# A two-layer graph network on one core: layer 0 with 32-column matmuls, and three pieces of work on GpSimd

## The chip, the cores and the metric

One core of a Trainium2 chip runs the whole program. The metric is the device time of one execution in microseconds (us); lower is better. The change is in the first of four phases, the edge phase of layer 0.

## The reference, cut to what matters

There are 50,000 nodes with 160 features (64 scalars and 32 vectors of 3) and 25,000 edges sorted by destination. Layer 0 makes a message for each edge from the features of its source, sums the messages at the nodes, and multiplies the sum with the node's own features by full bilinear forms:

```python
def _tp(x0, x1, y0, y1, w000, w011, w101, w110):
    out0 = (einsum('eu,ev,uvw->ew', x0, y0, w000) + INV_SQRT3 * einsum('euk,evk,uvw->ew', x1, y1, w110)) / sqrt(fan0)
    out1 = (einsum('eu,evk,uvw->ewk', x0, y1, w011) + einsum('euk,ev,uvw->ewk', x1, y0, w101)) / sqrt(fan1)
m0, m1 = _tp(xj0, xj1, e0, e1, wm000, wm011, wm101, wm110)
agg = segment_sum(_merge(m0 + d0, m1 + d1), row, num_segments=N)
u0, u1 = _tp(x0, x1, a0, a1, wu000, wu011, wu101, wu110)     # x: node features, a: agg
x = _layernorm(x + (node_features + _merge(u0 + ud0, u1 + ud1)))
```

The form is linear in the aggregate, so the kernel applies it to each edge's message and sums the results at the nodes. Layer 1 is a lighter network of the same kind.

## The kernel before

The edges go in 50 **blocks** of 500 (`W`; four tiles of 125). `layer0_edges` writes the program of each engine by hand, and semaphores hold the engines to each other. Every engine walks the same list of 36 **slots** a block, in order: 8 z slots, 16 x0 slots and 12 x1 slots. Slots 0, 9, 18 and 27 (and 4, 13, 22, 31) are the z slots; groups g of the z slots run 0 to 7.

- **VectorE** (`multiply`, L765) makes one product a slot. An x0 slot multiplies two replicated rows of x0 (`sx0`, loaded by SyncE's queue from a copy in memory, a ring of four) by `a0P`, a copy of a0 in PSUM (L794). An x1 slot does the same from a PSUM bank (`ring`) and `a1T`. A z slot is two multiplications of 1500 columns into `pz` (L777), of which there are two buffers, so that z of group g waits until TensorE has used the sums of group g-2. It also writes the low half of two operands (`input_low`, L763) and, in three steps behind slots 21 to 23 (`rows_of`, L796 to L809), the row indices of the block's scatter.
- **TensorE** fills the ring (`fill`: z from weights 128 wide, L663; x1 by spreading rows, 64 wide, L671), contracts the products (`contract`: `w_dir`, 64 wide in two column halves, L684; `sel_w`, 32 wide in three column groups, L692), does 16 jobs for the next block (`prep`: transposes L591, replication L617, messages L621 to L626), and sums the block before in four steps (`sums`, L643 to L649). `W_AT`, `SEL_AT`, `FILL_AT`, `SUM_AT` and `PREP_AT` say in which slot each stands; the jobs and the sums share one bank, `small`, which ScalarE must empty before the next.
- **ScalarE** copies every job's bank (L965), makes the high half of each operand (`part_0`, L972, at slot 3: it waits for the rows that GpSimd gathers), copies the sums (L1012), scales edge features and counts duplicates (`count`, slot 17).
- **GpSimd** adds the two halves of a z product (`z_sums`, three adds of 500 columns, L512), splits x (L475, L479), multiplies edge features (L485), finds duplicates (L491, behind group 3), and behind groups 4 to 7 issues one indirect scatter of the block before (L501) and two indirect gathers of the block after next (L463, L465) each. A scatter waits for the landing of the one before; so do the sums of group 0 of the next block.

An f32 matmul shows as two in the trace, one for each of two passes.

Of the kernel before, what the change touches and what calls it, by code (L numbers as in the profile page):

```python
# [60 lines left out]

OP_END, _n = [], 0
for _s in SLOTS:
    _n += 2 if _s[0] == "z" else 1
    OP_END.append(_n - 1)
# [88 lines left out]
def layer0_edges(nc, tools, x, x0_d, upd, agg, upd_r, agg_r, src_v, dst_v, ea4_v, ea3_v, srcT, unitT, N, NB, RN,  # L154
# [50 lines left out]
    move = sb("move", [128, T])  # L205
    row = sb("row", [128, 2, T], I32)
# [89 lines left out]
    pool_done = sem("pool_done")  # L296
    in_high = sem("in_high")
# [20 lines left out]
    def made(b, o):  # L318
        return (b + 1) * NO + o + 1

# [37 lines left out]
    def _(sp):  # L358
# [40 lines left out]
        def main(b, q, more=True, more2=True, zeros={}):  # L399
# [4 lines left out]
            for s in range(NX0):  # L404
                hold(sp, op_done, made(b, OP_END[X0_SLOTS[s]]))
# [54 lines left out]
    def _(pool):  # L460
# [32 lines left out]

        def scatter(b, q, t):
            if t == 0:
                pool.wait_ge(zeroed, n_zeroed)
                hold(pool, rows_made, b * 3 + 6)
# [15 lines left out]

        def main(b, q, before=True, more=True, more2=True):

            n, r = b + 1, 1 - q
            for g in range(GROUPS):
                z_sums(b, g)
                if more and g == 0:
                    split_x(n, r)  # L520
# [3 lines left out]
                if g == 3:  # L524
                    duplicates(b, q)
                if more2 and g == 4:
# [28 lines left out]
        pool.sem_inc(rows_made, 3)  # L555
# [23 lines left out]
    def _(pe):  # L579
        HALVES = (slice(0, 64), slice(64, 128))  # L580
        SPLIT = ((0, 64), (64, P))
# [11 lines left out]

        def prep(b, q, j, first=False):
# [5 lines left out]
            if j == J_X0:  # L600
                hold(pe, gat[q], gathered(b, q))
                m = turn(bk, lambda t: xs[0:P, t, 0:M0], M0, ident)
            elif J_STK <= j < J_STK + 3:
                hold(pe, op_steps, b * 3 + 2)
                m = turn(bk, lambda t: parts[0:P, t, j - J_STK, :, :].rearrange("p a u -> p (a u)"), V3, identb, True)
# [7 lines left out]
            elif J_X1 <= j < J_X1 + 3:  # L613
                k = j - J_X1
                hold(pe, job_done, job_no(b, J_STK + 2) + 1)
                for c in HALVES:
                    m = pe.matmul(bk[c, 0:W], sel_rep[:, c], stk[:, q, k, :], start=True, stop=True)  # L617
            elif j == J_A0:
                hold(pe, job_done, job_no(b, J_S) + 1)
                for c in HALVES:  # L620
                    pe.matmul(bk[c, 0:W], msg_a[:, c], xeT[:, 0, :], start=True, stop=False)  # L621
                for c in HALVES:
                    m = pe.matmul(bk[c, 0:W], msg_s[:, c], xpeT[:, :], start=False, stop=True)
            else:
                for c in HALVES:
# [26 lines left out]
        def fill(b, q, j):  # L652
# [22 lines left out]
        def contract(b, u):  # L675
            c = COLUMN[u]
            at = slice(64 * c, 64 * c + 64)
            if UNITS[u][3] == "w":
                n, of, i, h = UNITS[u][4:8]
                if h == 0:  # L680
                    pe.wait_ge(op_done, made(b, OP_END[UNITS[u][2]]))
# [14 lines left out]
        def main(b, q, before=True, more=True):  # L696
            for j in range(NSLOT):
# [4 lines left out]
                for n in range(J_X1):  # L702
# [8 lines left out]
                for n in range(J_X1, NPREP):  # L711
                    if more and PREP_AT[n] == j:
# [45 lines left out]
    def _(dve):  # L758
# [6 lines left out]
        def multiply(b, q, j):  # L765
            def free(slots, n):
# [29 lines left out]
        def rows_of(b, q, step, first):  # L796
            at, n = ds(b * T, T), b * 3 + 3
            if step == 0:
                dve.wait_ge(cnt_ready, b * T + 2 * T)
                dve.scalar_tensor_tensor(out=move[0:P, :], in0=cnt[0:P, :], scalar=1.0, in1=gap[0:P, at],  # L800
                                         op0=ALU.min, op1=ALU.mult).then_inc(rows_made, 1)
            elif step == 1:
                dve.wait_ge(rows_made, n + 1)
                dve.tensor_tensor(row_all[0:P, at], move[0:P, :], idx_all[0:P, at], ALU.add).then_inc(rows_made, 1)
            else:
                if not first:
# [1354 lines left out]
```

## Time and profile before

| | |
|---|---|
| Time, median of 3 runs | 5068.29 us (5061.83 to 5074.54) |
| The profiled execution | 5070.88 us, span 5068.9 us |
| TensorE matmul busy | 4514.9 us (89%) x25848 |
| VectorE busy | 4144.2 us (82%) x6126 |
| GpSimd busy | 3514.3 us (69%) x2815 |
| ScalarE busy | 2075.1 us (41%) x5258 |
| Layer 0's edge phase | about the first 3350 us; 2 phases of nodes and layer 1's edges follow |

Read it by stage: the shares of the whole span mix four phases with different limits. The blocks of layer 0 repeat every 65 us or so, so one block, followed around from an event to the same event of the next, shows what each waits for. Idle time of an engine costs something only if it lies on that round.

### The profile page before, as it was taken

Reading aid. Unit: us, or ns where it says so; the run is one execution under the profiler, and the core shown is the slowest. Engines: PE = TensorE matmul, PEld = TensorE weight load, DVE = VectorE, ACT = ScalarE, POOL = GpSimd, SP = SyncE. Lnnn points to the kernel's source line nnn. Section 1 sums busy time; section 2 is a strip of 40 time slices with the busy share of each in tenths; the row PEclk is TensorE's granted clock in tenths of the full one; section 3 lists DMA queues with packets and bytes.
Section 4 is the critical chain, followed back from the end, with each engine's and each line's share of the span. In section 5 each row is a group of like instructions: output and inputs, shape, how many; then the busy total and the mean of one; then the engine's idle time right before and its main releaser. Section 6 shows DMA issues by size and latency. Waiting matters only on the chain. (4 is left out here: it accounts for less than half of the span.)

```text
span 5068.9 us, 98711 instructions
## 1 busy us (share of the span) xinstructions
PE 4514.9 (89%) x25848; PEld 2269.4 (45%) x25848; DVE 4144.2 (82%) x6126; ACT 2075.1 (41%) x5258; POOL 3514.3 (69%) x2815
## 2 busy tenths in 40 slices
PE   1889999999999998999999999988989999996887
PEld 0333333333333333333333333335756777664665
DVE  2889999999999998999999999976875666664887
ACT  1333333333333333333333333325654444443666
POOL 2578777777787777777777787760006888885666
PEclk9999999999999999999999999999999999998999
DMA  5966677676776676666676777748985666665987
GB/s 144 301 153 154 163 162 157 163 162 154 165 158 158 158 158 152 162 157 159 157 154 155 163 158 160 164 119 249 287 242 92 106 106 106 106 106 126 249 248 209
DMA packets 601078, 836.51 MB, mean 165 GB/s; under 512 B 233571, under 2 KB 526123, under 8 KB 601001
## 3 DMA queue, kind: packets, MB, share of 16 engines
q1 hardware_dynamic: 378920, 748.25, 58.0%
q0 software_dynamic: 214400, 84.80, 12.4%
q10 hardware_dynamic: 7680, 2.54, 0.2%
q8 instruction: 34, 0.56, 0.0%
q14 instruction: 44, 0.35, 0.0%
HBM read 656.29 MB, written 177.06 MB: 164 GB/s over the span
## 5 line engine op out<-in xcount | busy, mean ns | idle before, releaser
L512 POOL TENSOR_TENSOR pz<-pz 128x500 f32<-128x500 f32 x1200 | 1470.3, 1255 | 529.6 <-DVE pz L777 418.5
L684 PE MATMUL acc<-px,w_dir 128*64 128x500 f32 x5600 | 1337.5, 591 | 8.5 <-DVE px L794 8.3
L794 DVE TENSOR_TENSOR px<-sx,a0P 128x1000 f32<-128x1000 f32 x800 | 947.4, 1184 | 24.0 <-DMA sx<-x_rows 19.1
L777 DVE TENSOR_TENSOR pz<-ring,a1T 128x1500 f32<-128x1500 f32 x400 | 686.2, 1716 | 243.0 <-PE acc L692 229.5
L794 DVE TENSOR_TENSOR px<-ring,a1T 128x1000 f32<-128x1000 f32 x600 | 714.7, 1191 | 3.2 <-PE ring L671 1.5
L777 DVE TENSOR_TENSOR pz<-ring,x1T 128x1500 f32<-128x1500 f32 x400 | 683.4, 1709 | 0.0
L684 PEld LDWEIGHTS acc<-px,w_dir 128*64 128x64 f32 x5600 | 391.6, 138 | 524.1 <-issue 432.0
L1526 POOL DMA_INDIRECT xg<-x,idst x200 | 253.6, 1268 | 451.5 <-DMA ef<-in_edge_attr_dram 358.5
L501 POOL DMA_INDIRECT upd<-osum,row x200 | 404.6, 2023 | 142.4 <-issue 87.5
L692 PE MATMUL acc<-pz,sel_w 128*32 128x500 f32 x2400 | 460.6, 630 | 11.0 <-POOL pz L512 11.0
L1535 POOL DMA_INDIRECT agg<-osum,row x200 | 411.0, 2055 | 78.0 <-issue 56.7
L671 PE MATMUL ring<-stk,sel_x 96*64 96x500 bf16 x2400 | 378.8, 394 | 21.6 <-DVE px L794 16.6
L663 PE MATMUL ring<-x0hl,w 128*128 128x500 f32 x800 | 289.2, 443 | 5.7 <-DVE pz L777 3.5
L463 POOL DMA_INDIRECT xs<-in_x_dram,isrc x200 | 249.3, 1246 | 64.5 <-issue 55.3
L465 POOL DMA_INDIRECT xd<-in_x_dram,idst x200 | 242.7, 1214 | 60.9 <-issue 60.9
L1184 PE MATMUL sbank<-w_skip,nT 128*125 128x192 f32 (+2 forms) x1200 | 226.8, 346 | 49.1 <-ACT nT L1192 44.1
L671 PEld LDWEIGHTS ring<-stk,sel_x 96*64 96x64 bf16 x2400 | 113.9, 111 | 317.5 <-issue 213.3
L663 PE MATMUL ring<-a0hl,w 128*128 128x500 f32 x800 | 246.5, 390 | 0.0
L663 PEld LDWEIGHTS ring<-x0hl,w 128*128 128x128 f32 x800 | 119.6, 189 | 267.5 <-issue 101.9
L965 ACT ACTIVATE xeT<-small 128x500 f32<-128x500 f32 x200 | 117.4, 587 | 281.5 <-PE small L591 281.5
L1966 ACT ACTIVATE ob<-z,offz,rsz 125x160 f32<-125x160 f32 x400 | 175.5, 509 | 134.8 <-DVE offz L2046 134.8
L965 ACT ACTIVATE a1T<-small 128x500 f32<-128x500 f32 x150 | 88.1, 587 | 341.7 <-PE small L626 341.7
(216 smaller groups left out, 7856.6 us busy)
## 6 DMA issues: line engine op xcount, KB each, us to landing
sx<-x_rows SPq DMA_DIRECT2D x1600, 250.0 KB
agg<-zero SPq DMA_DIRECT2D x50, 672.0 KB
al<-agg SPq DMA_DIRECT2D x50, 672.0 KB
shT<-unit_by_tile SPq DMA_DIRECT2D x150, 187.5 KB, 4.1
upd<-zero SPq DMA_DIRECT2D x20, 1400.0 KB
xn<-in_x_dram SPq DMA_DIRECT2D x50, 560.0 KB
un<-upd SPq DMA_DIRECT2D x50, 560.0 KB
x<-x1n SPq DMA_DIRECT2D x50, 560.0 KB
```

The source lines that it names most:

```text
L463: pool.indirect_dma_start(xs[0:P, t, :], None, x, bass.IndirectOffsetOnAxis(ap=isrc[0:P, q, t:t + 1], axis=0)).then_inc(gat[q], 16)
L465: pool.indirect_dma_start(xd[0:P, t, :], None, x, bass.IndirectOffsetOnAxis(ap=idst[0:P, q, t:t + 1], axis=0)).then_inc(gat[q], 16)
L501: pool.indirect_dma_start(upd, bass.IndirectOffsetOnAxis(ap=row[0:P, q, t:t + 1], axis=0), osum[0:P, t, :], None, compute_op=ALU.add).then ...
L512: pool.tensor_tensor(p[:, k, :], p[:, k, :], p[:, 3 + k, :], ALU.add).then_inc(pool_done, 1)
L663: m = pe.matmul(to[:, i, 0:W], wt[:, part, 4 * g:4 * g + 4, :].rearrange("u w v -> u (w v)"), hl[:, q, :], start=(part == 0), stop=(part = ...
L671: m = pe.matmul(to[64 * h:64 * h + 64, i, 0:W], sel[:, at + 64 * h:at + 64 * h + 64], of, start=True, stop=True)
L684: m = pe.matmul(acc0[at, 0:W], w_dir[:, n, :], (px0 if of == "x0" else px1)[:, i, h, :], start=(u in OPENS), stop=(u in CLOSES))
L692: m = pe.matmul(acc1[at, 0:W], sel_w[:, row:row + 32], pz[:, g % 2, k, :], start=(u in OPENS), stop=(u in CLOSES))
L777: dve.tensor_tensor(p[:, 3 * i:3 * i + 3, :], of[:, i, 0:W].unsqueeze(1).to_broadcast([128, 3, W]), by[:, q, :, :], ALU.mult).then_inc(op_ ...
L794: dve.tensor_tensor(to, of, by, ALU.mult).then_inc(op_done, 1)
L1526: pool.indirect_dma_start(xg[0:P, q, t, :], None, x1, at).then_inc(gat[q], 16)
L1535: pool.indirect_dma_start(agg, bass.IndirectOffsetOnAxis(ap=row[0:P, q, t:t + 1], axis=0), osum[0:P, q, t, :], None, compute_op=ALU.add).t ...
```

## The change

Four things change in layer 0's edge phase.

1. **32-column quarters.** Contractions of `w_dir`, spreads of x1, replications, messages and sums go as matmuls of at most 32 columns in four column groups, where they were 64 wide in two halves. The jobs that transpose x0 and the three parts of x1 become matmuls against the identity in quarters; the jobs 4 to 8 (`WHOLE_JOBS`) keep their transposes. Walking the list of slots, TensorE changes its column width (128, 64, 32) 39 times a block before and 22 times after.
2. **Two x0 products on GpSimd.** Slots 12 and 21 are skipped by VectorE; GpSimd makes them behind the z sums of groups 1 and 3, from `a0T` in SBUF. Those who wait for these products wait for `pool_x0`.
3. **Rows on GpSimd.** `rows_of` leaves VectorE and becomes five small operations of GpSimd behind the z sums of group 4, ahead of the first scatter and gathers.
4. **Other places in the list.** Sums at slots 4, 7, 10, 12 (3, 7, 9, 12 before), z contractions one slot earlier, and some jobs moved by one slot.

```diff
+POOL_X0 = [12, 21]
+POOL_X0_AFTER = [1, 3]
...
-W_AT = {1: 4, 2: 3, 3: 5, 5: 9, 6: 9, 7: 9, 8: 9}
-W_SPLIT = {7: 1, 8: 1}
-SEL_AT = {0: (8, 8, 8), 4: (11, 11, 11)}
+W_AT = {1: 4, 2: 3, 3: 5, 5: 9, 6: 9, 7: 10, 8: 9}
+W_SPLIT = {}
+SEL_AT = {0: (7, 7, 7), 4: (10, 10, 10)}
...
-SUM_AT = [3, 7, 9, 12]
-PREP_AT = [13, 15, 16, 18, 19, 20, 21, 22, 23, 24, 26, 27, 28, 30, 32, 34]
-LOW_AT = [13, 30]
-
-ROW_AT = [21, 22, 23]
+SUM_AT = [4, 7, 10, 12]
+PREP_AT = [13, 15, 16, 18, 19, 19, 20, 22, 23, 24, 25, 26, 28, 30, 32, 34]
+LOW_AT = [14, 30]
+
+WHOLE_JOBS = [4, 5, 6, 7, 8]
...
             for s in range(NX0):
-                hold(sp, op_done, made(b, OP_END[X0_SLOTS[s]]))
+                wait_products(sp, b, X0_SLOTS[s])
+                sp.sem_inc(PASSED[0], 1)
...
+        def rows_of(b, q):
+            n = b * 5 + 5
+            hold(pool, cnt_ready, b * T + 2 * T)
+            pool.tensor_scalar(later_[0:P, :], cnt[0:P, :], 1.0, None, ALU.min).then_inc(rows_made, 1)
+            hold(pool, rows_made, n + 1)
+            pool.tensor_tensor(move[0:P, :], later_[0:P, :], gap[0:P, ds(b * T, T)], ALU.mult).then_inc(rows_made, 1)
+            hold(pool, rows_made, n + 2)
+            pool.tensor_tensor(rowf[0:P, :], move[0:P, :], idx_all[0:P, ds(b * T, T)], ALU.add).then_inc(rows_made, 1)
+            hold(pool, rows_made, n + 3)
+            pool.tensor_copy(row_all[0:P, ds(b * T, T)], rowf[0:P, :]).then_inc(rows_made, 1)
+            pool.tensor_copy(row[0:P, q, :], rowf[0:P, :]).then_inc(rows_made, 1)
...
+        def product(b, j):
+            s = X0_SLOTS.index(j)
+            last = used(b, LAST_UNIT[X0_SLOTS[s - RX0]])
+            hold(pool, unit_done, last if s >= RX0 else last - NU)
+            hold(pool, job_done, job_no(b, J_A0) + 1)
+            hold(pool, ld_x0[s % RX0], (b * (NX0 // RX0) + s // RX0 + 1) * 32)
+            pool.tensor_tensor(px0[:, X0_RING[j], :, :], sx0[:, s % RX0, :, :],
+                               a0T[:, :].unsqueeze(1).to_broadcast([128, 2, W]), ALU.mult).then_inc(pool_x0, 1)
+
         def main(b, q, before=True, more=True, more2=True):
 
             n, r = b + 1, 1 - q
             for g in range(GROUPS):
                 z_sums(b, g)
+                if g in POOL_X0_AFTER:
+                    product(b, POOL_X0[POOL_X0_AFTER.index(g)])
...
                 if g == 3:
                     duplicates(b, q)
+                if g == 4:
+                    rows_of(b, q)
...
-        HALVES = (slice(0, 64), slice(64, 128))
-        SPLIT = ((0, 64), (64, P))
+        QUARTERS = tuple(slice(32 * c, 32 * c + 32) for c in range(4))
+        SPLIT = ((0, 32), (32, 64), (64, 96), (96, P))
...
+        def turn_quarters(bank_, srcs, K, ops):
+
+            for t in range(T):
+                for lo in range(0, K, 32):
+                    m = pe.matmul(bank_[lo:lo + 32, t * P:(t + 1) * P], srcs(t)[:, lo:lo + 32], ops[0:P, 0:P], start=True, stop=True)
+            return m
...
-                for h in range(2):
-                    m = pe.matmul(to[64 * h:64 * h + 64, i, 0:W], sel[:, at + 64 * h:at + 64 * h + 64], of,
+                for h in range(4):
+                    m = pe.matmul(to[32 * h:32 * h + 32, i, 0:W], sel[:, at + 32 * h:at + 32 * h + 32], of,
                                   start=True, stop=True)
...
-                m = pe.matmul(acc0[at, 0:W], w_dir[:, n, :], (px0 if of == "x0" else px1)[:, i, h, :],
-                              start=(u in OPENS), stop=(u in CLOSES))
+                for r in range(2):
+                    m = pe.matmul(acc0[64 * c + 32 * r:64 * c + 32 * r + 32, 0:W], w_dir[:, n, 32 * r:32 * r + 32],
+                                  (px0 if of == "x0" else px1)[:, i, h, :], start=(u in OPENS), stop=(u in CLOSES))
...
-                for n in range(J_X1):
+                for n in WHOLE_JOBS:
                     if more and PREP_AT[n] == j:
                         prep(b + 1, 1 - q, n)
...
         def multiply(b, q, j):
+            if j in POOL_X0:
+                return
...
                 if not first:
                     act.wait_ge(a0_ready, b)
+                    act.wait_ge(pool_x0, (b + 1) * len(POOL_X0))
                 to, of = a0T[:, :], bk[:, 0:W]
```

## Rows read from the trace of the kernel before

**Rows 1.** Windows: stretch, busy us of PE, PEld, DVE, ACT, POOL; PEclk, DMA, GB/s.

```profile
1527.60:1530.90 3.30, 3.30 (x23) 1.05 (x20) 0.55 (x1) 3.02 (x10) 3.30 (x4) 0.50 0.60 159
...
1200.00:2800.00 1600.00, 1487.72 (x8600) 597.06 (x8597) 1476.60 (x1202) 602.83 (x1538) 1253.12 (x980) 0.97 0.69 158
```

**Rows 2.** Groups by line, 1200 to 2800 us: busy us, mean ns | idle before.

```profile
L512 POOL TENSOR_TENSOR pz<-pz 128x500 f32<-128x500 f32 x591 | 724.2, 1255 | 238.6 <-DVE pz L777 175.1 <-DMA upd<-osum,row 33.6 <-DVE px L794 28.1
...
L501 POOL DMA_INDIRECT upd<-osum,row x97 | 196.5, 2026 | 46.3 <-issue 27.8 <-DMA upd<-osum,row 17.9 <-DVE pz L777 0.4
```

**Rows 3.** Waits, 1200 to 2800 us: total us, times, longest us.

```profile
ACT parts L972 <- DMA xd<-in_x_dram,idst: 148.1, 25, 7.6
...
DVE pz L777 <- PE acc L692: 113.4, 78, 5.8
...
PE small L643 <- ACT accs L1012: 59.0, 20, 3.6
```

**Rows 4.** Timeline of ScalarE: start us, length us, what, [idle before <-releaser].

```profile
1525.93 0.72 ACT L972 ACTIVATE parts<-xs 125x384 bf16<-125x384 f32 x1 [7.12 <-DMA xd<-in_x_dram,idst]
1526.55 0.43 ACT L1012 ACTIVATE accs<-small 125x320 f32<-125x320 f32 x1
...
1591.11 0.71 ACT L972 ACTIVATE parts<-xs 125x384 bf16<-125x384 f32 x1 [7.45 <-DMA xd<-in_x_dram,idst]
```

**Rows 5.** Timeline of TensorE where it resumes.

```profile
1527.28 0.33 PE L643 MATMUL small<-fold,acc0T 128*64 128x64 f32 x4 [3.07 <-ACT accs L1012]
...
1528.26 1.89 PE L692 MATMUL acc<-pz,sel_w 128*32 128x500 f32 x6
```

**Rows 6.** Timeline of VectorE, slots 9 to 21 of the same block.

```profile
1530.35 1.72 DVE L777 TENSOR_TENSOR pz<-ring,a1T 128x1500 f32<-128x1500 f32 x1 [4.08 <-PE acc L692]
...
1535.83 1.18 DVE L794 TENSOR_TENSOR px<-sx,a0P 128x1000 f32<-128x1000 f32 x1
1537.29 1.72 DVE L777 TENSOR_TENSOR pz<-ring,a1T 128x1500 f32<-128x1500 f32 x1 [0.29 <-PE acc L692]
...
1547.43 1.71 DVE L777 TENSOR_TENSOR pz<-ring,x1T 128x1500 f32<-128x1500 f32 x1
...
1552.38 0.65 DVE L800 SCALAR_TENSOR_TENSOR move<-cnt,gap 125x4 f32<-125x4 f32 x1
```

**Rows 7.** Timeline of GpSimd around the same block.

```profile
1533.87 3.70 POOL L512 TENSOR_TENSOR pz<-pz 128x500 f32<-128x500 f32 x3 [0.39 <-DVE pz L777]
1540.82 3.68 POOL L512 TENSOR_TENSOR pz<-pz 128x500 f32<-128x500 f32 x3 [3.25 <-DVE pz L777]
...
1549.32 3.69 POOL L512 TENSOR_TENSOR pz<-pz 128x500 f32<-128x500 f32 x3 [3.70 <-DVE pz L777]
...
1584.04 1.22 POOL L465 DMA_INDIRECT xd<-in_x_dram,idst  x1 [0.30 <-issue]
1587.22 3.66 POOL L512 TENSOR_TENSOR pz<-pz 128x500 f32<-128x500 f32 x3 [1.96 <-DMA upd<-osum,row]
```

**Rows 8.** Timeline of TensorE: the same groups with and without a change of width.

```profile
1503.01 1.04 PE L692 MATMUL acc<-pz,sel_w 128*32 128x500 f32 x6
1503.98 1.06 PE L626 MATMUL small<-xeT,msg_k 128*64 128x500 f32 x4
1504.87 1.01 PE L684 MATMUL acc<-px,w_dir 128*64 128x500 f32 x4
1505.71 0.59 PE L671 MATMUL ring<-stk,sel_x 96*64 96x500 bf16 x4
...
1518.96 0.33 PE L643 MATMUL small<-fold,acc0T 128*64 128x64 f32 x4 [0.84 <-ACT acc1T L1005]
...
1519.55 1.03 PE L684 MATMUL acc<-px,w_dir 128*64 128x500 f32 x4
```

**Rows 9.** Groups by line of GpSimd, whole span: its operations on 125x4.

```profile
L1995 POOL TENSOR_TENSOR rsz<-vez,half 125x4 f32<-125x4 f32 x100 | 104.8, 1048 | 18.4 <-POOL vez L1993 18.2 <-DVE al L2028 0.2
...
L1993 POOL TENSOR_SCALAR vez<-mvz 125x4 f32<-125x4 f32 x100 | 23.1, 231 | 15.5 <-DVE mvz L2041 14.1 <-issue 0.7 <-ACT ob L1966 0.7
```

More of the change, by code:

```diff
@@ L59 @@
 NSRC = _n
+POOL_X0 = [12, 21]
+POOL_X0_AFTER = [1, 3]
 OP_END, _n = [], 0
-for _s in SLOTS:
-    _n += 2 if _s[0] == "z" else 1
+for _j, _s in enumerate(SLOTS):
+    _n += 2 if _s[0] == "z" else 0 if _j in POOL_X0 else 1
     OP_END.append(_n - 1)
@@ L205, in layer0_edges @@
     move = sb("move", [128, T])
+    later_ = sb("later", [128, T])
+    rowf = sb("rowf", [128, T])
     row = sb("row", [128, 2, T], I32)
@@ L319, in made, with wait_products @@
         return (b + 1) * NO + o + 1
+    def wait_products(eng, b, j):
+        if j in POOL_X0:
+            eng.wait_ge(pool_x0, (b + 1) * len(POOL_X0) + POOL_X0.index(j) + 1)
+        else:
+            eng.wait_ge(op_done, made(b, OP_END[j]))
     def used(b, u):
@@ L601, in prep @@
                 hold(pe, gat[q], gathered(b, q))
[L602 removed]
+                m = turn_quarters(bk, lambda t: xs[0:P, t, 0:M0], M0, ident)
             elif J_STK <= j < J_STK + 3:
                 hold(pe, op_steps, b * 3 + 2)
[L605 removed]
+                m = turn_quarters(bk, lambda t: parts[0:P, t, j - J_STK, :, :].rearrange("p a u -> p (a u)"), V3, identb)
             elif J_XE <= j < J_XE + 4:
@@ L615, in prep @@
                 hold(pe, job_done, job_no(b, J_STK + 2) + 1)
-                for c in HALVES:
+                for c in QUARTERS:
                     m = pe.matmul(bk[c, 0:W], sel_rep[:, c], stk[:, q, k, :], start=True, stop=True)
@@ L619, in prep @@
                 hold(pe, job_done, job_no(b, J_S) + 1)
-                for c in HALVES:
+                for c in QUARTERS:
                     pe.matmul(bk[c, 0:W], msg_a[:, c], xeT[:, 0, :], start=True, stop=False)
-                for c in HALVES:
+                for c in QUARTERS:
                     m = pe.matmul(bk[c, 0:W], msg_s[:, c], xpeT[:, :], start=False, stop=True)
             else:
-                for c in HALVES:
+                for c in QUARTERS:
                     m = pe.matmul(bk[c, 0:W], msg_k[:, c], xeT[:, 1 + j - J_A1, :], start=True, stop=True)
@@ L710, in main @@
                         sums(b - 1, 1 - q, h)
-                for n in range(J_X1, NPREP):
-                    if more and PREP_AT[n] == j:
+                for n in range(NPREP):
+                    if more and n not in WHOLE_JOBS and PREP_AT[n] == j:
                         prep(b + 1, 1 - q, n)
@@ L794, in multiply, with main @@
             dve.tensor_tensor(to, of, by, ALU.mult).then_inc(op_done, 1)
[L796 to L806, printed above, removed]
-                    dve.wait_ge(osum_free, b)
-                hold(dve, rows_made, n + 2)
-                dve.tensor_copy(row[0:P, q, :], row_all[0:P, at]).then_inc(rows_made, 1)
-        def main(b, q, more=True, first=False):
+        def main(b, q, more=True):
             dve.wait_ge(job_done, job_no(b, NPREP - 1) + 1)
@@ L814, in main @@
                 multiply(b, q, j)
-                if j in ROW_AT:
-                    rows_of(b, q, ROW_AT.index(j), first)
                 if j in LOW_AT and more:
@@ L933, in _ @@
         dve.wait_ge(u_out, 160)
-        main(0, 0, first=True)
+        main(0, 0)
         sweep(dve, main)
```

14 lines of the change are left out of this document (8 added, 6 removed).

## The prediction

> **What bounds the kernel now.** I read the windows first. From 1200 to 2800 us TensorE's matmuls are busy 1487.72 us of 1600, VectorE 1476.60, GpSimd 1253.12, at a granted clock of 0.97 [rows 1]. No engine is idle enough to be ignored, and none is full, so a ring of waits across engines has to set the time. The waits name it: ScalarE's first copy for the next block waits for the landing of the gathers, 148.1 us in 25 times; TensorE waits for ScalarE's copy of the sums, 59.0 us; VectorE's z products wait for TensorE, 113.4 us [rows 3].
>
> Then I followed one block around in the timelines. ScalarE starts `parts` at 1525.93 and again at 1591.11: 65.18 us a block [rows 4]. The links between, each ending where the next begins:
>
> - `parts`, then the copy of the first sums; TensorE resumes at 1527.28: 1.35 us [rows 4, 5].
> - The second sums and the `sel_w` contraction of group 0 run, and VectorE starts z of slot 9 at 1530.35: 3.07 us [rows 5, 6].
> - VectorE goes from slot 9 to the end of z of slot 18, at 1547.43 + 1.71 = 1549.14, nearly without a gap: 18.79 us [rows 6].
> - GpSimd starts the z sums of group 4 at 1549.32: 0.18 us [rows 7].
> - Sums, scatter and two gathers for each of groups 4 to 7, with nothing idle, until the last gather is issued at 1584.04 + 1.22 = 1585.26: 35.94 us [rows 7].
> - It lands, and `parts` starts at 1591.11: 5.85 us [rows 4, 7].
>
> The sum is 65.18. What matters is what is not in it: VectorE's second half (slots 19 to 35) and TensorE's. VectorE has 4.08 us of idle time ahead of slot 9 [rows 6] and TensorE 3.07 ahead of its sums [rows 5]; time saved there only makes these waits longer. GpSimd has slack in the first half alone: 0.39 + 3.25 + 3.70 us ahead of groups 2, 3 and 4, and 1.96 ahead of group 0 [rows 7], 9.3 in all.
>
> **Part by part, per block.**
>
> *The product of slot 12.* VectorE's 1.18 us operation at 1535.83 [rows 6] goes; the next begins some 0.08 earlier than its end, so 1.10 us leave the third link. It is hidden only if z of slot 13, which waited 0.29 us for TensorE already [rows 6], cannot start earlier. The changed list helps there: the `sel_w` contraction of group 1 now stands ahead of the fill of z 3 instead of behind it. I take -1.1, with ends 0 and -1.4.
>
> *The product of slot 21.* It lies in VectorE's second half, off the ring: 0. If the idle 4.08 us were gone it would be worth 1.1.
>
> *Both on GpSimd.* No row has this operation. The nearest, an add of 500 columns, takes 1255 ns [rows 2]; twice that is 2.5 us, so 5.0 for both. They stand in the first half, in the slack of 7.3 us ahead of groups 2 to 4 [rows 7]. The first makes the sums of group 2 late by 2.5 - 0.39 = 2.1, of which the 3.25 ahead of group 3 absorb all; the second fits the 3.70 ahead of group 4, less the 1.1 that VectorE arrives earlier: 0.1 us is left. Price 0, up to +0.5.
>
> *Rows on GpSimd.* Their departure from VectorE (first step 0.65 [rows 6]) is in its second half: 0. Their arrival is in the fifth link, ahead of every gather. Five operations on 125x4, each waiting for the one before except the last: a TENSOR_SCALAR there takes 0.231 us and the follower started 18.2/100 = 0.18 us after it [rows 9]. Five of these and four gaps are 5 x 0.23 + 4 x 0.18 = 1.9; since starts overlap a little and the copies have one input, I take 1.5. The lower end, half the price of each operation and three gaps, is 1.1. The upper end takes the one TENSOR_TENSOR on 125x4, 1.048 us, for the two of them [rows 9]: 2 x 1.05 + 3 x 0.23 + 4 x 0.18 = 3.5. That row is a power and this is a product and a sum, so I stay near the TENSOR_SCALAR. Queued behind these steps are the scatter and all gathers.
>
> *What hides a part of that.* The scatters of lines L501 had 46.3 us of idle time ahead of them in these 24.5 blocks (97 scatters, four a block) [rows 2], 1.9 a block, where four undisturbed ones have 4 x 0.2 = 0.8. So 1.1 us a block on average is a wait of the second scatter for the landing of the first. Rows that delay both equally hide nothing if the landing takes equally long; if the landing is held up by the traffic issued at that moment (VectorE's slot 17 lets SyncE issue the clearing of `agg`), the delay is filled from that wait. I take -0.8, with ends 0 and -1.1.
>
> *Quarters.* Width changes first. A pair of 64-wide contractions takes 1505.71 - 1504.87 = 0.84 us, the same group behind a 32-wide one 1504.87 - 1503.98 = 0.89, and the three-column group 1503.98 - 1503.01 = 0.97 with a change at its end [rows 8]: some 0.1 us a change and up to 0.05 for the first weights. 39 - 22 = 17 fewer are 1.7 to 2.5 us of TensorE. The throughput of the contractions stays: each column group still sees the same passes. Three column groups at once take no longer than two (0.97 less one change, against 0.84 [rows 8]); that four do is not in the trace. The transposes of x0 in quarters put four f32 pieces on each of two column groups instead of four whole ones, some +0.3 us. In all TensorE saves 1.5 us, in a stretch that is off the ring but for the second link: there one change goes, at half clock (0.50 from 1527.6 to 1530.9 [rows 1]), behind the 3.07 us in which TensorE did nothing [rows 5]. The contraction took 1.89 us there against 1.04 at full clock [rows 5, 8]. That idle time stays, so the low clock does too. I take -0.2.
>
> *Issue.* The quarters double TensorE's instructions: eight matmuls and eight weight loads in 0.84 us, 52 ns each, and 26 ns in the spreads. From 1518.96 to 1519.55 sixteen matmuls and sixteen loads pass in 0.59 us, 18 ns each [rows 8], so I price it at 0; the second sums, doubled, could cost +0.5 on the ring.
>
> *Other places.* The first sums at slot 4 take away the wait of 0.84 us for `acc1T` [rows 8], which only lengthens the next one: 0. One new coupling: the duplicates on GpSimd come 2 us later, ScalarE's `count` waits for them, and behind it on ScalarE stand the copies of the jobs 3, 4 and so on, which TensorE waits for. TensorE is then about 2 us late in the second half, where VectorE has 4.08 us: 0.
>
> Sum: -1.1 + 1.5 - 0.8 - 0.2 = **-0.6 us a block**. Over the 47 blocks that run at full pace, -28 us. The profiled execution took 5070.9 us, of which 5068.9 are its span, and lies 2.6 above the median: 5070.9 - 28 - 2.6 = **5040 us**.
>
> One rule speaks against the quarters. In the trace three column groups ran at the full rate of each [rows 8]. The Trainium skill ("TensorE: Matmul & The Clock Gate", Part 3, measured speedup) gives 2.38 times for three column tiles with 512 moving columns, not 3. By that rule a contraction in quarters would be about a quarter slower, 6 us of TensorE a block; by the row it costs nothing. The row is of this kernel, and I go by it.
>
> **Rivals.**
>
> - *The ring is closed by GpSimd alone* (chance 0.25, no change). Its slack of 9.3 us takes in 5.0 + 1.5, and of the 2.8 left 1.96 are the wait for a landing, which stays. Wherever VectorE arrives late once, GpSimd is late for the rest of the block. Then half or more of the 1.1 us of the product is lost and -0.6 becomes -0.05 to +0.3: 5066 to 5082, or a little under 5066 where only some blocks do it; centre 5068. For it: z sums of group 4 would start with 0.1 us of slack.
> - *The rows cost what they show* (0.17, slower). No part hides behind the second scatter and the price is 2 to 3 us, ahead of each gather: +2.0 to +3.0 - 1.3 = +0.7 to +1.7 a block, 5100 to 5150 us, centre 5110. It decides from the point where the rows, less what the scatter's wait gives back, exceed 1.3 + 0.3 us. Against it: 0.231 us for the nearest simple operation [rows 9].
> - *Four column groups don't run at once* (0.08, slower). If four take the time that three at a time would, contractions, spreads and messages, about 33 us of TensorE a block (28 pairs at 0.84 [rows 8], the others some 10), become 44; less 1.5 for the changes of width and some 5 of idle time and low clock, +4.5 us a block: 5280. For it: the trace never has four.
> - *More is gained* (0.12, faster). The rows go wholly under the wait, and z 13 gains the whole 1.4: -1.3 to -1.5, 5000 us.
>
> The forecast has 0.38. Faster by over 0.3% (under 5053; 0.3% is what a measurement of this kernel can tell from no change) is forecast and last rival: 0.50. Within it 0.25, slower 0.25. The range leaves out the quarters' rival and the tips of the others: 4990 to 5120.
>
> **What would show it.** In the changed profile: (a) the block, `parts` to `parts`, at 64.6 us; (b) slot 9 to the end of slot 18 at 17.7 us or less; (c) five small operations behind group 4's sums, 1.5 us from first start to last end; (d) less idle time ahead of the second scatter; (e) GpSimd's product at 2.3 to 2.5 us and almost no wait ahead of group 4; (f) eight 32-wide matmuls of a pair of contractions in 0.84 us; (g) VectorE still idle by some 4 us ahead of slot 9, TensorE by 3 or more ahead of the second sums. The prediction is wrong if (f) fails, if the sums of group 4 start later than z 18 ends, or if an idle time in (g) vanishes, since then another engine closes the ring.

## The result: 2.3% slower, and the profile after

| | before | after |
|---|---|---|
| Time, median of 4 runs each | 5066.45 us (5061.83 to 5074.54) | 5190.63 us (5172.14 to 5196.42) |
| Ratio, 95% interval | | 1.0227 [1.0208, 1.0245] |
| The profiled execution | 5070.88 us, span 5068.9 | 5190.27 us, span 5188.4 |
| `parts` to `parts`, mean over 42 blocks | 65.2 us | 67.6 us |

2.4 us more in each of 48 blocks is 115 us, nearly all of the 119 us between the two profiled executions. The windows (columns as in [rows 1]) of the same stretch:

```profile
1200.00:2800.00 1600.00, 1438.18 (x14622) 614.36 (x14622) 1343.23 (x1040) 573.44 (x1445) 1347.68 (x1115) 0.95 0.66 154
```

TensorE, VectorE and the DMA are busy for less of it than before, GpSimd for more ([rows 1]), and none is full: again waits set the time. The granted clock is 0.95, for 0.97 before. The waits of the same window (total us, times, longest us), lines that [rows 3] does not have or has smaller:

```profile
DVE pz L827 <- PE ring L710: 181.2, 58, 7.3
...
ACT junk L1066 <- POOL dup L505: 56.1, 23, 3.1
...
PE small L631 <- ACT stk L998: 40.8, 23, 2.5
...
PE ring L710 <- issue: 35.3, 12, 4.0
```

VectorE now waits 181 us for the refill of the z operands, twice and more a block; before, it waited above all for the contraction ahead of them, 113.4 us [rows 3]. The block that [rows 4 to 7] followed, on ScalarE, TensorE, VectorE and GpSimd (start us, length us, what, [idle before <-releaser]):

```profile
1511.81 0.72 ACT L1005 ACTIVATE parts<-xs 125x384 bf16<-125x384 f32 x1 [8.10 <-DMA xd<-in_x_dram,idst]
...
1533.23 0.31 ACT L1066 ACTIVATE junk<-dup 125x125 f32<-125x125 f32 x1 [2.82 <-POOL dup L505]
...
1534.84 0.56 ACT L998 ACTIVATE stk<-small 96x500 bf16<-96x500 f32 x1
...
1578.80 0.72 ACT L1005 ACTIVATE parts<-xs 125x384 bf16<-125x384 f32 x1
...
1647.80 0.73 ACT L1005 ACTIVATE parts<-xs 125x384 bf16<-125x384 f32 x1 [7.29 <-DMA xd<-in_x_dram,idst]
```

```profile
1513.14 0.32 PE L690 MATMUL small<-fold,acc0T 128*32 128x64 f32 x8 [3.45 <-ACT accs L1045]
...
1531.25 2.68 PE L732 MATMUL acc<-px,w_dir 128*32 128x500 f32 x21
1536.20 0.62 PE L631 MATMUL small<-ident,xe 125*128 125x125 f32 x4 [2.27 <-ACT stk L998]
1537.89 1.06 PE L631 MATMUL small<-ident,xe 125*128 125x125 f32 x4 [1.07 <-ACT xeT L998]
...
1564.64 1.01 PE L740 MATMUL acc<-pz,sel_w 128*32 128x500 f32 x6
1569.63 1.20 PE L710 MATMUL ring<-x0hl,w 128*128 128x500 f32 x2 [3.97 <-issue]
...
1581.08 1.86 PE L732 MATMUL acc<-px,w_dir 128*32 128x500 f32 x16
1582.76 0.61 PE L718 MATMUL ring<-stk,sel_x 96*32 96x500 bf16 x8
```

```profile
1515.65 1.72 DVE L827 TENSOR_TENSOR pz<-ring,a1T 128x1500 f32<-128x1500 f32 x1 [3.87 <-PE acc L740]
...
1542.56 1.72 DVE L827 TENSOR_TENSOR pz<-ring,a1T 128x1500 f32<-128x1500 f32 x1 [6.10 <-PE ring L710]
...
1570.86 1.72 DVE L827 TENSOR_TENSOR pz<-ring,a1T 128x1500 f32<-128x1500 f32 x1 [4.53 <-PE ring L710]
...
1586.57 1.71 DVE L827 TENSOR_TENSOR pz<-ring,a1T 128x1500 f32<-128x1500 f32 x1
```

```profile
1529.64 2.35 POOL L546 TENSOR_TENSOR px<-sx,a0T 128x1000 f32<-128x1000 f32 x1
1531.94 1.18 POOL L505 TENSOR_TENSOR dup<-eq,lower 125x500 f32<-125x500 f32 x1
1534.43 3.64 POOL L538 TENSOR_TENSOR pz<-pz 128x500 f32<-128x500 f32 x3 [1.32 <-DVE pz L827]
1538.04 0.24 POOL L511 TENSOR_SCALAR later<-cnt 125x4 f32<-125x4 f32 x1
1538.53 0.20 POOL L513 TENSOR_TENSOR move<-later,gap 125x4 f32<-125x4 f32 x1 [0.26 <-POOL later L511]
...
1539.57 0.18 POOL L518 CAST row<-rowf 125x4 int32<-125x4 f32 x1
1541.34 2.05 POOL L527 DMA_INDIRECT upd<-osum,row  x1 [1.60 <-issue]
...
1550.42 2.03 POOL L527 DMA_INDIRECT upd<-osum,row  x1 [0.20 <-issue]
...
1572.24 1.21 POOL L479 DMA_INDIRECT xd<-in_x_dram,idst  x1 [0.30 <-issue]
```

The prediction's links, read from these, first block: 1.33; 2.51; slot 9 to the end of slot 18, 0.18 ahead of 1534.43, 18.60; 0.18; group 4 to the last gather 39.02; landing 5.35: 66.99, against 65.18. The next block took 69.00. Three things can be read from these rows:

1. **Rows.** The five small operations that make the row indices take 1.71 us, from 1538.04 to 1539.75, and then GpSimd is idle for another 1.60 before the scatter starts (0.17 to 0.20 where nothing stands ahead). That is 3.3 us ahead of every gather.
2. **Duplicates.** They start behind the second product, at 1531.94. ScalarE idles 2.82 us for them, so its copy of `stk`, queued behind `count`, is late (1534.84); TensorE idles 2.27 us for that copy and 1.07 more for the next (jobs 4 and 5 now share slot 19); and VectorE idles 6.10 us for the refill queued behind both.
3. **A jump.** At 1565 TensorE stands still for 3.97 us and nothing that the profile shows holds it. The rows of the loop's own line tell what it is (duration ns min/median/max; the page's rows of DMA queues behind it: packets, MB):

```profile
L341 PEldq COMPARE_BRANCH  x23: 83/4080/5158, 347.5 to 3321.0; - x23
```

```profile
q8 instruction: 320, 5.24, 0.5%
```

TensorE's jump back, every second block, takes 4.1 us (there are 22; the last of the 23 branches, 83 ns, leaves the loop). Before, the same row had 0.215 us as its median, and the instruction queue brought 34 packets (0.56 MB), not 320. These are 16 KB packets; now they come all through the loop, before none came inside it. The trace counts 2,750 TensorE instructions in the loop's body of two blocks, 1,674 before. The block after a jump pays: from `parts` to slot 9 it takes 7.3 us instead of 3.9 (means), so one block takes 69.0 and the next 66.2.

### The profile page after: what moved, and what is told of

It is laid out like the page before. It is cut to its first block and busy times, and to the rows that moved or that the text cites. A ratio compares the mean times of both kernels' runs of the same rounds, so it can differ in the third digit from the quotient of the medians.

```text
span 5188.4 us, 126415 instructions
## 1 busy us (share of the span) xinstructions
PE 4527.9 (87%) x39348; PEld 2355.6 (45%) x39348; DVE 3991.0 (77%) x5876; ACT 2078.5 (40%) x5258; POOL 3798.5 (73%) x3165
## 5 line engine op out<-in xcount | busy, mean ns | idle before, releaser
L732 PE MATMUL acc<-px,w_dir 128*32 128x500 f32 x11200 | 1456.5, 610 | 5.2 <-DVE px L844 5.2
L844 DVE TENSOR_TENSOR px<-sx,a0P 128x1000 f32<-128x1000 f32 x700 | 829.4, 1185 | 6.0 <-DMA sx<-x_rows 4.5
L732 PEld LDWEIGHTS acc<-px,w_dir 128*32 128x32 f32 x11200 | 397.2, 113 | 518.9 <-issue 463.7
L718 PE MATMUL ring<-stk,sel_x 96*32 96x500 bf16 x4800 | 456.8, 389 | 2.2 <-DVE pz L827 1.8
L718 PEld LDWEIGHTS ring<-stk,sel_x 96*32 96x32 bf16 x4800 | 153.4, 98 | 298.2 <-issue 237.1
L631 PE MATMUL small<-ident,xe 125*128 125x125 f32 x800 | 133.2, 293 | 169.6 <-ACT stk L998 107.4
L546 POOL TENSOR_TENSOR px<-sx,a0T 128x1000 f32<-128x1000 f32 x100 | 234.2, 2342 | 19.9 <-DMA sx<-x_rows 19.9
```

What stands on the lines that cost most here:

```text
L718: m = pe.matmul(to[32 * h:32 * h + 32, i, 0:W], sel[:, at + 32 * h:at + 32 * h + 32], of, start=True, stop=True)
L732: m = pe.matmul(acc0[64 * c + 32 * r:64 * c + 32 * r + 32, 0:W], w_dir[:, n, 32 * r:32 * r + 32], (px0 if of == "x0" else px1)[:, i, h, :] ...
L844: dve.tensor_tensor(to, of, by, ALU.mult).then_inc(op_done, 1)
```

## The experiments

The edits, by letter; each run below names those it has. S, writing out TensorE's loop:

```diff
-        sweep(pe, main)
+        for b in range(1, NB - 1):
+            main(b, b % 2)
```

V puts the row indices back on VectorE, with the `rows_of` and `ROW_AT` of the kernel before:

```diff
-                if g == 4:
-                    rows_of(b, q)
...
                 multiply(b, q, j)
+                if j in ROW_AT:
+                    rows_of(b, q, ROW_AT.index(j), first)
```

D puts the duplicates first:

```diff
                 z_sums(b, g)
+                if g == 3:
+                    duplicates(b, q)
                 if g in POOL_X0_AFTER:
                     product(b, POOL_X0[POOL_X0_AFTER.index(g)])
-                if g == 3:
-                    duplicates(b, q)
```

**Jump and rows: e1 (S), e2 (V), e3 (S and V), and e4, the kernel before with four blocks in TensorE's loop.**

```diff
-        sweep(pe, main)
+        with pe.Fori(0, (NB - 2) // 4) as i:
+            for k in range(4):
+                main(4 * i + 1 + k, (1 + k) % 2)
```

> The changed kernel, but TensorE's program of layer 0 is written out for all 50 blocks instead of a loop over two; nothing else differs, and TensorE issues the same matmuls. Theory A (the backward jump): in the changed kernel the jump that closes TensorE's loop takes 3.5 to 5.2 us, 23 times, where it took 0.2 before, because the loop's body has outgrown what stays resident, so without the jump about 23 x 4.2 = 97 us go: 5085 to 5105 us, and every block has TensorE resume to slot 9 in 2 to 3 us. Theory B (TensorE in quarters is slower or is fed too slowly as such, and the long jump lies in slack): no change, 5175 to 5195 us. Theory C (straight code has to be fetched all the time and is worse than a loop): above 5200 us.

> The changed kernel with the three row steps back on VectorE behind slots 21 to 23; the loop and its long jump stay. Theory R (the rows lie ahead of all gathers on GpSimd and cost there their own 1.7 us and 1.6 us more ahead of the scatter, less a wait of 1.1 us that they fill: +2.2 us a block): 50 x 2.2 = 110 us less if nothing else becomes late, at most; since in every second block TensorE is late by itself after the jump, 55 us less is the least: 5080 to 5135 us. Theory J (the jump alone sets the loss, and TensorE closes the ring): 5175 to 5195 us, no change.

> The changed kernel with both: TensorE's program written out, rows on VectorE. What is left of the change is the quarters and the two products on GpSimd. If both losses add (jump 97, rows up to 110) and the rest of my sum holds (-1.1 for the product, -0.2 for one change of width, a block): 4990 to 5030 us, faster than before. If GpSimd's products eat their gain, or another engine closes the ring: 5050 to 5080, like before. If quarters cost by themselves: above 5080.

> The kernel before with one edit: TensorE's loop runs over four blocks instead of two, so its body grows from about 1,700 to about 3,350 instructions (as the trace counts them) while every matmul, width and order stays. 12 backward jumps instead of 23. Theory A (a body over some size between 1,700 and 2,750 is no longer resident, whatever is in it): each of the 12 jumps takes 3.5 to 5 us instead of 0.2, and some 12 x 3 = 35 us are lost, 5090 to 5120 us, since part of the idle time falls into waits that TensorE has anyway. Theory B (the jump is long because of the quarters' small instructions): jumps of 0.2 us, no change, 5060 to 5075 us.

Measured: e1 5164.44 us, 1.0175 of before [1.0150, 1.0201]; e2 5144.51, 1.0139 [1.0103, 1.0175]; e3 5130.98, 1.0102 [1.0077, 1.0128]; e4 5093.75, 1.0029 [1.0015, 1.0044]. What makes the jump long was right: e4, which changes nothing but the length of the body, has it, with 200 packets in the instruction queue.

```profile
L744 PEldq COMPARE_BRANCH  x12: 83/4441/5183, 474.7 to 3361.5; - x12
```

Its price was not: e1 lies between its theories (5085 to 5105, and 5175 to 5195), e2 is 10 us above the upper end of theory R, and both edits together left 1.0%, where I had expected a gain, or no loss. That is the case I had put down to the quarters themselves, but in e3's trace the loss is a wait: GpSimd waits ahead of the sums of group 5 for VectorE, and VectorE waits for the refill (GpSimd's row, then VectorE's):

```profile
1521.97 3.71 POOL L527 TENSOR_TENSOR pz<-pz 128x500 f32<-128x500 f32 x3 [3.82 <-DVE pz L815]
```

```profile
1518.44 1.72 DVE L815 TENSOR_TENSOR pz<-ring,a1T 128x1500 f32<-128x1500 f32 x1 [6.75 <-PE ring L697]
```

GpSimd's wait is 1.0 to 3.8 us in all but a few blocks. In the changed kernel the rows stand just ahead of it and make GpSimd late enough not to wait there. So the late duplicates were next.

**The late duplicates: f1 (S, V, D) and f2 (S, V, and the jobs in their old slots).** f2's edit:

```diff
-PREP_AT = [13, 15, 16, 18, 19, 19, 20, 22, 23, 24, 25, 26, 28, 30, 32, 34]
+PREP_AT = [13, 15, 16, 18, 19, 20, 21, 22, 23, 24, 26, 27, 28, 30, 32, 34]
```

> The kernel of e3_straight_rows_dve, with the duplicates of the equality matrix made on GpSimd ahead of the second product (slot 21) instead of behind it. Theory A (the second product makes the duplicates 2.3 us late; ScalarE's count waits for them, the last copy of stk stands behind count, TensorE's next job waits for that copy, the refill for the z of group 5 comes late, VectorE idles some 6.8 us ahead of it and GpSimd 2.0 to 3.8 us ahead of the sums of group 5): ScalarE's 3.0 us ahead of count and TensorE's 2.4 us in slot 19 shrink to under 0.7, GpSimd's wait ahead of group 5 goes, 1.7 of 38.7 us leave that link, 5131 - 47 x 1.7 = 5050. Theory B (the jobs 4 and 5 stand both in slot 19, ahead of the refill; their length does it, not the wait): under 15 us gained, 5115 to 5131. Theory C (the landing of the gathers, 5.4 us against 4.2, is the rest of the loss and grows by what is gained elsewhere): 5110 or more, with a landing above 6 us.

> The kernel of e3_straight_rows_dve with the jobs in the slots of the kernel before (job 5 in slot 20 instead of 19, jobs 6, 8 and 9 too). Theory A (late duplicates): the wait for the copy of stk stays at 2.4 us and GpSimd still waits 2 us ahead of group 5: 5110 to 5131. Theory B (two jobs of 2 us ahead of the refill of slot 19 hold it up): 2 us of VectorE's 6.8 go and with them most of GpSimd's wait: 5060. Both in part: 5080 to 5100.

Measured: f1 5042.63, 0.9935 [0.9914, 0.9957]; f2 5050.56, 0.9959 [0.9946, 0.9972]. Theory A hit f1 within 8 us. But f2 came too, against it and within 10 us of theory B: there TensorE still waits for `stk` (121 us in 50 times), yet the refill stands ahead of job 5 again and no longer waits for two jobs. So the late duplicates cost time only together with the changed job slots. In f1 ScalarE's wait is all but gone:

```profile
1278.00 0.31 ACT L1071 ACTIVATE junk<-dup 125x125 f32<-125x125 f32 x1 [0.18 <-POOL dup L506]
```

**One part alone: f3 (before with the two products on GpSimd) and f4 (before with the rows on GpSimd).** Their edits are those parts of the change's diff: for f3 `POOL_X0`, `wait_products` and `product`, for f4 `rows_of` on GpSimd.

> The kernel before, with the two x0 products of slots 12 and 21 on GpSimd and nothing else of the change. Prediction's term for the products: -1.1 us a block, up to +0.5 if GpSimd closes the ring: -0.6 x 47 gives 5048, -1.1 x 47 gives 5024. Theory A (the duplicates come 2.3 us late and TensorE's second half with them): a wait of VectorE for the refill ahead of the z of group 5, and of GpSimd behind it, as in e3: +0.5 to +1.5 us a block, 5100 to 5145. No effect: 5076.

> The kernel before, with the rows of the scatter made on GpSimd behind the sums of group 4 (five operations, as in the change), nothing else. The trace of after shows 1.7 us of operations and 1.6 us idle behind them ahead of the first scatter, 3.3 in all, of which 1.1 went into the second scatter's wait: +2.2 us a block, 5076 + 103 = 5180. The prediction's term: +1.5 - 0.8 = +0.7, 5109. If GpSimd's waits elsewhere in the ring take more of it: 5090 to 5109.

Measured: f3 5066.79, 0.9985 [0.9970, 0.9999]; f4 5122.99, 1.0103 [1.0081, 1.0125]. f3 refutes theory A for the kernel before: its duplicates are late too (ScalarE waits 73.5 us for them from 1200 to 2800 us), its jobs stand in their old slots, and nothing is lost.

In f4 group 4 to the last gather takes 39.0 us instead of 37.0, but the landing takes 2.5 instead of 4.2 (means): of the 2.0 us only some 0.2 are left on these two links. The rest of the 1.0 us a block comes by another way. GpSimd, 2 us later, also reaches the sums of the next block's first groups later; TensorE waits for these (its weight loads 69.1 us from 1200 to 2800 us, 16.1 before) and VectorE for TensorE, so that `parts` to slot 9 takes 4.8 us instead of 4.5, and slots 9 to 18 take 19.7 instead of 19.2 (means). In the block that starts at 1546.39 (TensorE's contraction of group 0, then VectorE's slot 13):

```profile
1549.92 1.03 PE L708 MATMUL acc<-pz,sel_w 128*32 128x500 f32 x2 [0.17 <-POOL pz L526]
```

```profile
1558.61 1.72 DVE L793 TENSOR_TENSOR pz<-ring,a1T 128x1500 f32<-128x1500 f32 x1 [0.88 <-PE acc L708]
```

Why the landing is shorter is not shown. The idle time ahead of the scatter is there too:

```profile
1511.96 2.05 POOL L515 DMA_INDIRECT upd<-osum,row  x1 [1.53 <-ACT xeT L964]
```

**Do the losses add? g1 (f1 and f2 together), g2 (the changed kernel with D alone), g3 (V and D, the loop kept), g4 (f3 with D).**

> f1_dup_first and f2_old_prep together (TensorE's program straight, rows on VectorE, duplicates ahead of the second product, jobs in their old slots). Each alone took GpSimd's wait ahead of the sums of group 5 away and gave 88 and 80 us. If they cure the same wait (theory A: one chain, from the duplicates over count, stk and the jobs to the refill), the second adds little: 5035 to 5045. If they cure two different ones, another 20 us or more: 5020 or less.

> The changed kernel with nothing else than the duplicates ahead of the second product (loop and rows on GpSimd kept). If the losses add: 5190 - 88 = 5102. Theory D (losses lie on parallel arms of one ring: with the rows on GpSimd, their 3.3 us stand where GpSimd would else wait 2.0 to 3.6 us for the z of group 5, so the chain of the duplicates costs nothing there): 5170 to 5190.

> f1_dup_first with TensorE's loop over two blocks put back: the price of the 23 jumps where nothing else covers them. Between e2 and e3, with the wait of the duplicates in place, it was 13 us. By the jumps' own length, 3.5 to 5.2 us against 0.2, up to 23 x 4 = 92: 5135. If the ring has the room that e2 had: 5055.

> f3_before_products with the duplicates ahead of the second product. If their lateness held TensorE back here as well (its wait for the copy of stk is 115.8 us in 52 times), GpSimd's 37.4 us from the sums of group 4 to the last gather falls towards 36.9 and VectorE's stretch gains nothing: 5045. If halves leave VectorE enough room for it: no change, 5060 to 5067.

Measured: g1 5053.64, 0.9949 [0.9935, 0.9963]; g2 5132.89, 1.0108 [1.0072, 1.0145]; g3 5112.95, 1.0069 [1.0048, 1.0091]; g4 5077.16, 1.0002 [0.9984, 1.0021]. g1: one and the same wait. g2: between both theories. g3: in a ring without the wait of the duplicates the 22 jumps back cost 1.3%, some 68 us, where e2 against e3 had them at 19. g4: nothing to gain, and my expectation of 5045 was wrong; with the jobs in their old slots late duplicates cost nothing.

**The rest of the cube, and what is good in the change: h1 (S, D), h2 (S, V and all products on VectorE), h3 (before with S), h4 (g3 with `w_dir` in halves as before).** The edits of h2 and h4 beside those letters:

```diff
-POOL_X0 = [12, 21]
+POOL_X0 = []
```

```diff
-                for r in range(2):
-                    m = pe.matmul(acc0[64 * c + 32 * r:64 * c + 32 * r + 32, 0:W], w_dir[:, n, 32 * r:32 * r + 32],
+                m = pe.matmul(acc0[at, 0:W], w_dir[:, n, :],
```

> f1_dup_first with the rows made on GpSimd as in the change: TensorE's program straight, duplicates first. The rows add 1.7 us of operations and 1.6 us of idle time ahead of the first scatter. If a shorter landing gives half of it back, as in f4 (the rows alone: +47 us): 5043 + 47 = 5090. If nothing gives way: +2 a block or more, 5137. If as small as between g3 and g2: 5063.

> e3_straight_rows_dve (TensorE straight, rows on VectorE) with all sixteen x0 products on VectorE again, so quarters and their placements alone. Prediction's term: the product of slot 12 is worth 1.1 us on the ring: 5043 + 52 = 5095 against f1, which has the products and not their lateness. If the products only moved the wait (VectorE then waits for TensorE): 5043 to 5060.

> The kernel before with TensorE's loop over two blocks written out; nothing of the change. Its 23 jumps take 0.2 us each, so if only the jumps matter: 5074, no difference. If straight code is better or worse by itself (its instructions then come in through the DMA queue all the time, which lies beside the gathers and the x0 loads): more than 10 us either way.

> g3_loop_rows_dve_dup_first (loop kept, rows on VectorE, duplicates first) with the w_dir contractions in halves again: some 2330 instructions of TensorE in the loop instead of 2750 (before 1674). If the jump is long above a size that lies between 2330 and 2750: jumps of 0.2 us, and 5050 or less. If that size is under 2330: jumps of 3.5 us or more, and 5113 or a little more for the changes of width that come back.

Measured: h1 5121.67, 1.0085 [1.0062, 1.0108]; h2 5052.32, 0.9941 [0.9917, 0.9964]; h3 5082.31, 1.0002 [0.9990, 1.0014]; h4 5167.18, 1.0178 [1.0152, 1.0203]. h1: the rows cost 1.5% against f1, more than the 1.0% of f4, although the landing again is shorter, 2.8 us instead of f1's 4.7 (means). h3: straight code gives nothing by itself. h2 against f1: the products give nothing. h4: 2,302 instructions are still too many for a short jump. It is also 1.1% above g3, and not the little that I expected: halves amid quarters cost TensorE, whose busy time goes up: 1489.37 us in 1600, 62.4 a block of 67.07 us, against 59.5 in g3. By the order of the rows in its timeline it changes column width about 49 times a block, g3 about 22 times: 2.9 us for 27 changes fit the 0.1 us a change that the prediction had read.

The eight combinations of the three, as ratios to before:

| | loop, rows GpSimd | straight, rows GpSimd | loop, rows VectorE | straight, rows VectorE |
|---|---|---|---|---|
| duplicates late | 1.0227 (after) | 1.0175 (e1) | 1.0139 (e2) | 1.0102 (e3) |
| duplicates first | 1.0108 (g2) | 1.0085 (h1) | 1.0069 (g3) | 0.9935 (f1) |

Each ratio is good to 0.2 or 0.35%. From f1, each cause alone costs 1.3 to 1.7% (jump 1.34, rows 1.50, duplicates 1.67), in sum 4.5; all three cost 2.9. Undone alone in the changed kernel they give 0.5, 0.9 and 1.2. The duplicates' share holds for the changed job slots alone (f2, f3).

**Placements and quarters: i1 (before with the placements alone) and i2 (i1 with the x1 fills in quarters).** i1 takes `W_AT`, `W_SPLIT`, `SEL_AT`, `SUM_AT`, `PREP_AT`, `LOW_AT` and `WHOLE_JOBS` from the change, with every matmul as before. i2:

```diff
-                for h in range(2):
-                    m = pe.matmul(to[64 * h:64 * h + 64, i, 0:W], sel[:, at + 64 * h:at + 64 * h + 64], of,
+                for h in range(4):
+                    m = pe.matmul(to[32 * h:32 * h + 32, i, 0:W], sel[:, at + 32 * h:at + 32 * h + 32], of,
```

> The kernel before with the placements of the change alone (contractions, sums, jobs and lower halves in their new slots, the jobs 4 to 8 ahead of the sums); all in halves, nothing new on GpSimd. If the quarters carry the gain of h2 (0.9941 of before) by sparing 17 changes of width: 0.998 to 1.003 of before. If the placements carry it: 0.994 to 0.996, about 5052, in the loop of two blocks.

> i1_places with the x1 fills of the ring in quarters, eight matmuls instead of four: some 1850 instructions of TensorE in the loop. If the jump becomes long by its size only above that: jumps of 0.2 us and a time within 10 us of i1. If 1850 is above it: jumps of 3.5 to 5 us, 20 to 80 us above i1.

Measured: i1 5027.65, **0.9895** [0.9877, 0.9912]; i2 5114.85, 1.0060 [1.0040, 1.0080]. i1 beats both kernels and every other run, and both its expectations. In i2 96 matmuls and as many weight loads more (1,866 instructions instead of 1,674) make the jump long, and cost 1.65%. That it is the jump and not the quarters shows block by block: the blocks after a jump take 68.5 us and those between 63.5 (means), where i1 has 64.1 throughout. The loop's line in i1 and i2:

```profile
L330 PEldq COMPARE_BRANCH  x23: 83/215/229, 340.8 to 3160.9; - x23
```

```profile
L330 PEldq COMPARE_BRANCH  x23: 83/3771/4010, 342.0 to 3242.6; - x23
```

What goes with i1's gain stands in its trace (which of the moved places does it was not tried alone): TensorE's wait for the copy of the first sums, 59.0 us before [rows 3], is all but gone. TensorE now makes the first sums 3.1 us ahead of `parts` (1504.45, 1507.55), not 7.0 (1518.96 [rows 8], 1525.93 [rows 4]), and is still at work when ScalarE, behind `parts`, copies them. The granted clock is 1.00 from 1200 to 2800 us, where before it fell to 0.50 in nearly every block behind that wait [rows 1], and the contraction of group 0 takes 1.04 us, not 1.89 [rows 5]. The wait, the window and the contraction:

```profile
PE small L645 <- ACT accs L1014: 2.2, 5, 0.8
```

```profile
1200.00:2800.00 1600.00, 1478.08 (x8740) 595.31 (x8738) 1566.79 (x1225) 607.40 (x1548) 1280.16 (x1000) 1.00 0.70 161
```

```profile
1509.72 1.04 PE L694 MATMUL acc<-pz,sel_w 128*32 128x500 f32 x6
```

## Why the prediction was wrong, by its own steps

I forecast 5040 (4990 to 5120); it was 5191. No rival held the jump or the chain of the duplicates. Step by step:

- **"Issue" (0), failed.** I had seen that the instructions double and priced only their passing, 18 ns each. The jump was not looked at. Shown by e4 and by i2 against i1. It costs 0.5% in this kernel, 1.3 to 1.65% in a tight ring (g3, i2). Each jump back takes 3.4 to 5.8 us in the kernels that have it. The Trainium skill ("Advanced Engine Details and Errata", ISA Cache) gives TensorE a cache of 128 KB in lines of 16 KB with 256 instructions each. That would hold 2,048. The traces agree in kind (16 KB packets, none in the loop of before), but 1,866 counted instructions were already too many. An estimate in packets says the same: h3, written out, has the code of 22 more passes and brings 162 - 34 = 128 packets more, 5.8 a pass, and i2's 192 more instructions are 0.75 of a line. So a body of about 5.8 packets stayed and one of about 6.6 did not, where the page has room for 8; no run here shows why.
- **"Other places", the coupling over `count` (0), failed.** The chain was named in the prediction, link by link, and then set against VectorE's 4.08 us. But VectorE's slack lies ahead of slot 9 and the delay arises in slot 19: a stall of TensorE of 2.27 + 1.07 us becomes 6.10 of VectorE at the next refill, which stands behind both jobs, and reaches GpSimd's sums of group 5, on the ring. It costs 1.2% here (g2), 1.67% against f1 (e3), and next to nothing with job 5 back in slot 20 (f2).
- **"Other places", the rest (0), failed the other way.** The placements alone are worth -1.05% (i1). There `parts` to slot 9 takes 3.5 us instead of 4.5 and slots 9 to 18 take 18.4 instead of 19.2 (means), which is VectorE's own work without a gap; the links behind give 0.8 of it back. The prediction had said of TensorE's wait ahead of the second sums "That idle time stays, so the low clock does too." In i1 both went. In the changed kernel they stayed where no jump had come before: 3.45 us of idle time at 1513.14, a granted clock of 0.95.
- **Rows (+1.5, less 0.8), mis-sized.** The five operations took 1.71 us. The other 1.60 us are idle time ahead of the scatter that the profile puts down to issue and that has no counterpart where a scatter follows the long adds; that its preparation ran beside those is my reading, not shown. The 1.1 us ahead of the second scatter were filled as foreseen (0.20 idle at 1550.42). Together +3.3 - 1.1 = +2.2 for +0.7. Alone they cost 1.0 us a block (f4, +1.0%): the landing gives 1.8 back, and 0.7 comes through GpSimd's later sums, which the prediction did not follow. The rival "the rows cost what they show", centre 5110, gives about f4's 5123, though in f4 a part of the rows is hidden, which that rival denied.
- **The product of slot 12 (-1.1), mis-sized: some -0.2.** Slots 9 to 18 took 18.43 us in h2 and 18.20 in f1. The saved time is spent at the next operand that VectorE does not make alone, in f1:

```profile
1274.38 0.67 DVE L799 TENSOR_TENSOR x0hl<-small,x0hl 64x500 fp32r<-64x500 f32 x1 [0.73 <-ACT x0hl L1006]
```

  I had looked only at z of slot 13. Both products together: f1 against h2, 0.9935 [0.9914, 0.9957] and 0.9941 [0.9917, 0.9964], no difference.
- **Both on GpSimd (2.5 us each), right:** 2.34 and 2.35. They fitted the slack as computed (f3 loses nothing); what did not fit was the operation queued behind the second.
- **Quarters run at full rate, right:** sixteen matmuls in 1582.76 - 1581.08 = 1.68 us, two pairs at 0.84. The rule of 2.38 times for three tiles (the Trainium skill, "TensorE: Matmul & The Clock Gate", Part 3) is not what this trace shows. **That they save 1.5 us of TensorE, not borne out:** busy per block is 59.2 us in i1 (1478.08 x 64.10 / 1600) and 59.2 in h2 (1467.21 x 64.60 / 1600). The granted clock was 1.00 in i1 and 0.98 in h2, though, so up to 1.3 us of h2's could be the low clock, and a saving of that size is not excluded. It does not reach the time: h2 is 0.4% slower than i1, with S beside the quarters, and on another chip.

Of the signs named: (d) and (f) held, (e) did for the product's length but not ahead of group 4 (1.32 us of idle time), (c) nearly for the operations and not for the gap behind them, (a) and (b) failed, and (g) failed in every second block: at 1586.57 VectorE starts slot 9 without a wait, which was given as the mark of another engine closing the ring.

The time forecast, 5040, came out in f1 (5042.63), which is not the changed kernel, and by luck: there the products are worth 0, the rows are absent, and the gain is that of the placements, which the prediction had at 0.

## What to carry to other kernels

Count an engine's instructions between a loop's head and its jump before doubling them: a jump back that takes 0.2 us can take 4 once the body no longer fits, and which side of that a kernel is on shows in the branch's own row and in the packets of the instruction queue. When something is put on an in-order engine, follow what stands behind it to the first place where the ring can feel it, and compare it with the slack at that place, not with the largest slack of the engine. Causes on one ring neither add nor show alone: three that cost 4.5% singly cost 2.9% together, and undoing one gave as little as 0.2% (h1 against g2), which is within the noise. And look at the granted clock behind a wait before calling its idle time free: here the contraction behind it took 1.89 us, and 1.04 once the wait was gone (i1).

## What was not expected of the hardware

The third step of the rows on VectorE, a cast of 125x4 elements, takes 0.15 us in most blocks of the kernel before and 0.35 us in e3, but 3.5 in i1 and 4.2 in f1. Groups by line of e3 and of i1 (busy us, mean ns), and the timeline of i1 with GpSimd's adds:

```profile
L847 DVE CAST row<-row_all 125x4 int32 x24 | 8.3, 346 | 0.0
```

```profile
L811 DVE CAST row<-row_all 125x4 int32 x25 | 87.7, 3507 | 0.0
```

```profile
1538.68 3.67 POOL L514 TENSOR_TENSOR pz<-pz 128x500 f32<-128x500 f32 x3
...
1538.92 3.47 DVE L811 CAST row<-row_all 125x4 int32 x1
```

In i1 it starts 0.24 us after the three adds and ends 0.04 after them. The Trainium skill ("SBUF — State Buffer", Who interferes with whom) says that a VectorE copy or cast in a two-port mode and a GpSimd operation hold one port pair, each for its whole length; the trace agrees. Whether the cast gets in between two back-to-back adds differs. In e3, in the block whose adds start at 1521.97 (shown behind e1 to e4), it does:

```profile
1522.88 0.38 DVE L847 CAST row<-row_all 125x4 int32 x1
```

It starts 0.91 us after the adds and ends 1.29 after them, just behind the first, so most of its 0.35 us is a wait too. In i1 it started under the first add as well, and waited for all three; what decides is not shown. A cast in another slot of i1 might give VectorE up to 3 us a block; whether the ring would feel it was not tried.
